# Delta-rule attention: 31 of 49 taps as diagonal products, the first inversion level solved directly, key ahead of query

### Which function is being tuned?

```python
q = short_conv_silu(x @ Wq, conv_q_w)      # 4 taps per channel; k and v likewise
beta = sigmoid(x @ Wb)
q, k = l2norm(q), l2norm(k); v = v * beta; kb = k * beta
# delta rule: A = strictly lower part of kb k^T, X = (I + A)^-1
u = X @ v;  delta_out = (q k^T, lower) @ u
# multi-scale convolution of v_direct along the sequence: 3, 15 and 31 taps per channel
outs = [dwconv_causal(v_direct, w) for w in (ms_w3, ms_w15, ms_w31)]
ms_out = (concat(outs) @ kernel_mix_w) @ channel_mixer_w
gate = concat([x, mean|ms_out|, mean|delta_out|, mean|v_direct|])
hdn = gelu(gate @ fusion_w1 + fusion_b1)
wts = softmax(hdn @ fusion_w2 + fusion_b2)            # 3 weights per head
o = wts0 * ms_out + wts1 * delta_out + wts2 * v_direct
return rmsnorm(o) * o_norm_w @ Wo                     # added to x
```

### What was edited?

- GpSimd multiplies the identity by each of the 31 taps of two channel groups, which gives 62 diagonal matrices of 128 x 128 in SBUF (`diag`); TensorE multiplies them with shifted windows of `vpad` and adds up in one PSUM bank. The 62 products are put between the steps of the inversion. The 18 taps of the other two scales stay on VectorE.
- Level 0 is no longer made by products: XT is the identity less the masked A, and X its transpose.
- ScalarE, not VectorE, copies BX to Y; the next BX waits for X alone, and the next X Y for XT; the last level makes XT only.
- Key and value come first; query's short convolution goes to GpSimd, and its activation, norm, turning and the product with the key are done inside the loop.
- The eight products of `xn` with the fusion's first weights are made at level 1, into a bank opened by a product with zeros; Gelu and the second fusion product go chunk by chunk; the mean sizes are reduced branch by branch; loads are ordered and waited for in four groups, two of them issued by ScalarE.

```diff
+DIAG_AT = (0, 16, 31, 47, 62)
...
+    diag = sb("diag", [P, DC, TAPS[2], P])
...
+            e.dma_start(wqkv[:, K], chunked(w["Wk"])).then_inc(sem("k_weights"), 16)
+            e.dma_start(short[:], w["short"]).then_inc(sem("short_loaded"), 16)
+            e.dma_start(taps[2][:], w["ms31"]).then_inc(sem("taps_loaded"), 16)
+            e.dma_start(wb[:], chunked(w["Wb"])).then_inc(sem("beta_weights"), 16)
+            for t, src in loop_loads:
+                e.dma_start(t, src).then_inc(sem("loop_weights"), 16)
+            for t, src in last_loads:
+                e.dma_start(t, src).then_inc(sem("weights"), 16)
...
+            def spread_taps(g):
+                first, last = DIAG_AT[g], DIAG_AT[g + 1]
+                c, at = divmod(first, TAPS[2])
+                n = last - first
+                e.tensor_tensor(diag[:, c, at:at + n, :], ident[:].unsqueeze(1).broadcast_to([P, n, P]),
+                                taps[2][:, c, at:at + n].unsqueeze(2).broadcast_to([P, n, P]),
+                                ALU.mult).then_inc(sem("diag_made"), 1)
+
+            e.wait_ge(sem("taps_loaded"), 16)
+            spread_taps(0)
+            e.wait_ge(sem("short_loaded"), 16)
+            e.wait_ge(sem("pre_copied"), 3)
+            for j in range(4):
+                src = pre[:, Q, :, j:j + P]
+                over = short[:, Q, :, j:j + 1].broadcast_to([P, DC, P])
+                if j == 0:
+                    link(e.tensor_tensor(conv[:, Q], src, over, ALU.mult))
+                else:
+                    link(e.tensor_tensor(tapped[:], src, over, ALU.mult))
+                    link(e.tensor_tensor(conv[:, Q], conv[:, Q], tapped[:], ALU.add))
+            e.nop().then_inc(sem("q_convolved"), 1)
+            for g in range(1, 4):
+                spread_taps(g)
...
+            def spread(first, last):
+                for k in range(first, last):
+                    if k in DIAG_AT:
+                        e.wait_ge(sem("diag_made"), DIAG_AT.index(k) + 1)
+                    c, j = divmod(k, TAPS[2])
+                    t = e.matmul(bank[5][:, c * P:(c + 1) * P], diag[:, c, j, :], vpad[:, c, j:j + P],
+                                 start=j == 0, stop=j == TAPS[2] - 1)
+                return t
...
+            e.wait_ge(sem("k_weights"), 16)
+            project_turned(e, bank[2], wqkv[:, K], xnT).then_inc(sem("qkv_made"), 1)
+            e.wait_ge(sem("v_weights"), 16)
+            project_turned(e, bank[3], wqkv[:, V], xnT).then_inc(sem("qkv_made"), 1)
+            e.wait_ge(sem("q_weights"), 16)
+            project_turned(e, bank[1], wqkv[:, Q], xnT).then_inc(sem("qkv_made"), 1)
...
+            e.wait_ge(sem("vpad_made"), 1)
             e.wait_ge(sem("branch_copied"), 1)
-
-            for out, a, b in ((2, kT, kbT), (6, kT, qT)):
-                for h in range(NH):
-                    r, c = half(h)
-                    t = e.matmul(bank[out + h % 2][:, (h // 2) * P:(h // 2 + 1) * P], a[r, c, :], b[r, c, :],
-                                 start=True, stop=True)
-                t.then_inc(sem("products"), 1)
-            for level in range(LEVELS):
-                e.wait_ge(sem("B_masked"), level + 1)
+            spread(0, 6)
+            e.wait_ge(sem("first_XT"), 1)
+            for h in range(NH):
+                t = e.transpose(bank[1][:, h * P:(h + 1) * P], XT[:, h, :], ident[:])
+            t.then_inc(sem("first_X_turned"), 1)
+            spread(6, 10)
+
+            for level in range(1, LEVELS):
+                if level == 1:
+                    e.wait_ge(sem("first_B_masked"), 1)
+                    e.wait_ge(sem("first_X_copied"), 1)
+                else:
+                    e.wait_ge(sem("X_updated"), level - 1)
                 for h in range(NH):
                     t = e.matmul(bank[4][:, h * P:(h + 1) * P], BT[:, level % 2, h, :], X[:, h, :], start=True, stop=True)
                 t.then_inc(sem("BX_made"), 1)
-                e.wait_ge(sem("BX_copied"), level + 1)
-                for h in range(NH):
-                    t = e.matmul(bank[1][:, h * P:(h + 1) * P], XT[:, h, :], Y[:, h, :], start=True, stop=True)
-                t.then_inc(sem("XBX_made"), 1)
+                if level == 1:
+                    spread(10, 16)
+                elif level == 2:
+                    e.wait_ge(sem("q_activated"), 1)
+                    for c in range(DC):
+                        t = e.transpose(bank[6][:, c * P:(c + 1) * P], act[:, Q, c, :], ident[:])
+                    t.then_inc(sem("q_turned"), 1)
+                    spread(16, 21)
+                elif level == 3:
+                    spread(26, 32)
+                elif level == 4:
+                    e.wait_ge(sem("q_rows"), 1)
+                    turn_chunks(e, ident, bank[6], nat[:, Q].rearrange("p a b -> p (a b)")).then_inc(sem("q_rows_turned"), 1)
+                    spread(37, 42)
+                elif level == 5:
+                    spread(47, 54)
+                else:
+                    spread(54, 62).then_inc(sem("long_made"), 1)
+                e.wait_ge(sem("BX_copied"), level)
+                if level > 1:
+                    e.wait_ge(sem("XT_updated"), level - 1)
+                if level < LAST:
+                    for h in range(NH):
+                        t = e.matmul(bank[1][:, h * P:(h + 1) * P], XT[:, h, :], Y[:, h, :], start=True, stop=True)
+                    t.then_inc(sem("XBX_made"), 1)
                 for h in range(NH):
                     t = e.matmul(bank[0][:, h * P:(h + 1) * P], Y[:, h, :], XT[:, h, :], start=True, stop=True)
                 t.then_inc(sem("XBXT_made"), 1)
-            e.wait_ge(sem("X_updated"), LEVELS)
-            for h in range(NH):
-                t = e.matmul(bank[4][:, h * HW:(h + 1) * HW], XT[:, h, :], vb[:, h, :], start=True, stop=True)
-            t.then_inc(sem("u_made"), 1)
+                if level == 1:
+                    e.wait_ge(sem("loop_weights"), LOOP)
+                    e.matmul(bank[7][:], nothing[:, 0:P], nothing[:], start=True, stop=False)
+                    for oc in range(HC):
+                        for c in range(DC):
+                            e.matmul(bank[7][:, oc * P:(oc + 1) * P], fw1[:, c, oc * P:(oc + 1) * P], xnT[:, c, :],
+                                     start=False, stop=False)
+                elif level == 2:
+                    spread(21, 26)
+                elif level == 3:
+                    spread(32, 37)
+                elif level == 4:
+                    spread(42, 47)
+                elif level == 5:
+                    e.wait_ge(sem("qT_copied"), 1)
+                    for h in range(NH):
+                        r, c = half(h)
+                        t = e.matmul(bank[2 + h % 2][:, (h // 2) * P:(h // 2 + 1) * P], kT[r, c, :], qT[r, c, :],
+                                     start=True, stop=True)
+                    t.then_inc(sem("loc_made"), 1)
 
             e.wait_ge(sem("weights"), ALL)
+            e.wait_ge(sem("loc_copied"), 1)
             e.wait_ge(sem("ms_made"), 1)
+            e.wait_ge(sem("long_copied"), 1)
             for unit in range(12):
                 h, j, scale, chunk, side = unit // 3, unit % 3, unit // 4, unit // 2 % 2, unit % 2
                 rows, c = half(h)
                 t = e.matmul(bank[2][rows, c * P:(c + 1) * P], mix[:, side, j, :], ms[:, scale, chunk, :],
                              start=j == 0, stop=j == 2)
             t.then_inc(sem("mixed"), 1)
+            e.wait_ge(sem("XT_updated"), LAST)
+            for h in range(NH):
+                t = e.matmul(bank[4][:, h * HW:(h + 1) * HW], XT[:, h, :], vb[:, h, :], start=True, stop=True)
+            t.then_inc(sem("u_made"), 1)
+            e.wait_ge(sem("mixed_copied"), 1)
+            project_rows(e, bank[3][:, 0:D], mixedT, mixer).then_inc(sem("ms_out"), 1)
...
-                    e.matmul(bank[7][:, oc * P:(oc + 1) * P], fw1[:, c, oc * P:(oc + 1) * P], xnT[:, c, :],
-                             start=c == 0, stop=False)
-                t = e.matmul(bank[7][:, oc * P:(oc + 1) * P], fw1b[:, oc * P:(oc + 1) * P], absT[:], start=False, stop=True)
+                t = e.matmul(bank[7][:, oc * P:(oc + 1) * P], fw1b[:, oc * P:(oc + 1) * P], absT[:],
+                             start=False, stop=oc == HC - 1)
             t.then_inc(sem("hid_made"), 1)
-            e.wait_ge(sem("hid_done"), 1)
-            project_rows(e, bank[0][:, 0:G], hid, fw2, HC).then_inc(sem("logits_made"), 1)
+            for c in range(HC):
+                e.wait_ge(sem("hid_done"), c + 1)
+                t = e.matmul(bank[0][:, 0:G], hid[:, c, :], fw2[:, c, :], start=c == 0, stop=c == HC - 1)
+            t.then_inc(sem("logits_made"), 1)
...
+            e.wait_ge(sem("first_X_turned"), 1)
+            e.copy(flat(X), bank[1][:]).then_inc(sem("first_X_copied"), 1)
+
+            for level in range(1, LEVELS):
+                e.wait_ge(sem("BX_made"), level)
```

(197 more changed lines are left out.)

95 lines of the change are left out of this document (32 added, 63 removed).

### What does the profiler show before the change?

One profiled execution on the slowest core, in us unless ns is written; L12 is line 12 of the kernel. 1 busy time (PEld: TensorE's weight loads), 2 busy tenths in 40 slices (PEclk: granted clock), 3 DMA queues, 4 the chain that ended last, 5 costly groups with the idle time before them and its releaser, 6 DMA issues. The chain is left out here.

```text
span 2524.0 us, 67781 instructions
## 1 busy us (share of the span) xinstructions
PE 2276.3 (90%) x26335; PEld 1850.0 (73%) x26335; DVE 1704.4 (68%) x4080; ACT 1485.1 (59%) x2976; POOL 408.0 (16%) x347
## 2 busy tenths in 40 slices
PE   6999999778999999998567899999975999999949
PEld 5888888676777777776543788888854788888738
DVE  5777777437888888887743577777744677777632
ACT  3666666535777777776113366666642666666621
POOL 3222221002212212120000122222102222222000
PEclk9999999888999999999557899999976999999959
DMA  6776676265443443431113766766614766767426
GB/s 137 121 121 119 120 122 106 49 204 149 112 120 92 120 105 103 125 85 42 30 60 107 143 97 117 119 114 118 103 29 110 139 121 119 122 119 121 64 84 209
DMA packets 150490, 277.47 MB, mean 110 GB/s; under 512 B 32654, under 2 KB 70367, under 8 KB 150251
## 3 DMA queue, kind: packets, MB, share of 16 engines
q1 hardware_dynamic: 150252, 274.13, 52.8%
HBM read 118.86 MB, written 0.33 MB: 47 GB/s over the span
## 5 line engine op out<-in xcount | busy, mean ns | idle before, releaser
L1132 DVE TENSOR_REDUCE L3x_tops<-L3x_m_bank 128x1 f32<-128x448 f32 x448 | 262.6, 618 | 126.6 <-PE L3x_m_bank L904 124.3
L1132 DVE TENSOR_REDUCE L2x_tops<-L2x_m_bank 128x1 f32<-128x448 f32 x448 | 262.6, 618 | 123.2 <-PE L2x_m_bank L904 120.8
L454 ACT ACTIVATE L1x_prob<-L1x_p_s,L1x_neg_max 128x512 f32<-128x512 f32 (+1 forms) x400 | 274.9, 687 | 119.4 <-DVE L1x_neg_max L565 116.6
L1132 DVE TENSOR_REDUCE L0x_tops<-L0x_m_bank 128x1 f32<-128x448 f32 x448 | 262.4, 618 | 122.3 <-PE L0x_m_bank L904 120.2
L560 DVE CUSTOM_DVE_ANT_0 L1x_p_s<-L1x_p_s,L1x_mask 128x512 f32<-128x512 f32 (+1 forms) x400 | 273.4, 684 | 37.8 <-PE L1x_p_s L320 32.6
L1037 ACT ACTIVATE L2x_prob<-L2x_s_bank 128x512 f32<-128x512 f32 x448 | 219.4, 542 | 94.3 <-PE L2x_s_bank L915 92.9
L1037 ACT ACTIVATE L0x_prob<-L0x_s_bank 128x512 f32<-128x512 f32 x448 | 219.4, 542 | 91.8 <-PE L0x_s_bank L915 90.6
L1037 ACT ACTIVATE L3x_prob<-L3x_s_bank 128x512 f32<-128x512 f32 x448 | 219.4, 542 | 90.8 <-PE L3x_s_bank L915 89.5
L329 PE MATMUL L1x_p_t<-net_ident,L1x_prob 128*128 128x128 f32 x1568 | 239.7, 274 | 11.7 <-ACT L1x_probT L175 11.6
L329 PEld LDWEIGHTS L1x_p_t<-net_ident,L1x_prob 128*128 128x128 f32 x1568 | 192.9, 141 | 49.7 <-ACT L1x_probT L175 13.5
L320 PE MATMUL L1x_p_s<-L1x_k_stack,L1x_q_stack 96*128 96x512 f32 (+1 forms) x400 | 182.7, 458 | 1.8 <-DVE L1x_q_stack L544 1.8
(11 more groups left out here) (720 smaller groups left out, 4494.6 us busy)
## 6 DMA issues: line engine op xcount, KB each, us to landing
L0x_k_stack<-L0x_kT SPq DMA_DIRECT2D x336, 112.0 KB, 4.0
L2x_k_stack<-L2x_kT SPq DMA_DIRECT2D x336, 112.0 KB, 4.0
L3x_k_stack<-L3x_kT SPq DMA_DIRECT2D x336, 112.0 KB, 4.0
L1x_k_stack<-L1x_kT SPq DMA_DIRECT2D x288, 128.0 KB, 2.4
L3f_w<-in_L_ffn_w SPq DMA_DIRECT2D x16, 1024.0 KB, 9.3
L0x_ctx<-in_ctxT SPq DMA_DIRECT2D x14, 896.0 KB
L2x_ctx<-in_ctxT SPq DMA_DIRECT2D x14, 896.0 KB
L3x_ctx<-in_ctxT SPq DMA_DIRECT2D x14, 896.0 KB
```

What stands on the lines that cost most here:

```text
L454: e.activation(prob[:, h % P_RING, 0:nk], p_s[h % S_RING][:, 0:nk], ACT.Exp, bias=neg_max[:, odd, h:h + 1]).then_inc(sem("exped"), 1)
L1132: e.tensor_reduce(tops[:, b % 2, h, half:half + 1], m_bank[n % RING][:, 0:HALF], AX, ALU.max).then_inc(sem("m_free"), 1)
```

### How fast was the old version?

| | us |
|---|---|
| median of 3 runs | 2513.3 (2511.05 to 2516.91) |
| the profiled execution's own time | 2525.92 |
| its span in the trace | 2524.0 |
| TensorE busy in the span | 2276.3 (90%) |
| VectorE busy | 1704.4 (68%) |
| ScalarE busy | 1485.1 (59%) |
| GpSimd busy | 408.0 (16%) |
| the module `L1a`, first to last instruction | 1193.98 to 1310.3 |
| its inversion loop, first BX to last subtraction | 1222.2 to 1280.6 |

### What was predicted before the run?

Only the attention module changes and a barrier closes it, so what its own chain saves, the kernel saves: 8.4 (level removed) + 6 (preparation) + 8.5 (other levels) + 6.8 (tail) = 30 us, giving 2483 us, between 2471 and 2500.

### Faster or slower?

Change in run time: -1.2%.

| | before | after |
|---|---|---|
| median, us | 2512.63 (2511.05 to 2516.91, 4 runs) | 2487.36 (2471.89 to 2493.68, 4 runs) |
| profiled execution: own time, span | 2525.92, 2524.0 | 2485.25, 2483.4 |
| TensorE busy, mean clock in the span | 2276.3, 0.926 | 2250.2, 0.943 |
| attention module, its first instruction to the next module's first | 117.4 | 90.9 |
| of it: preparation, to the first BX of the loop | 28.2 | 36.5 |

The kernel is faster: ratio 0.9879, 95% interval 0.9847 to 0.9912, so 25 us less by the medians. The two spans differ by 40.6 us, but only 26.5 of that lies in the module that was changed. The rest is in modules with the same instructions, which differ by a few us from one execution to the next (the kernel before, run again beside the experiments, lay between 2497 and 2533 us).

The account below looks back on a forecast made before the run.

Parts of the forecast that it names:

- The loop: Attention module's loop: one level removed, 8.4 us, and the remaining six at 41.5 us against 50, 8.5 us less.
- one level less: Attention module's loop: the change removes one of seven levels, 59/7 = 8.4 us.
- a clock that rises because TensorE no longer idles: Loop: TensorE hardly idles, so its clock rises during level 1; levels 2 to 5 then take 6.4 us or less.
- 12 us for it: Loop, level 1: some 12 us, with the clock expected to rise during it.
- 0.29 us a product: TensorE's cost of a product at the high clock, against 0.47 at the low one.
- The preparation: Before the loop: key ahead of query and one convolution less on VectorE bring the first product some 6 us earlier.
- priced the diagonals at 18 us: GpSimd's 62 diagonals, 7936 elements at 2.25 ns each, take 18 us and end near 1221, ahead of their use.
- counter-case: Loop's clock stays low, levels take 10 to 14 us, slowed GpSimd holds back query and diagonals: 2519 us; slower 0.02.
- The tail: After the loop: eight fusion products leave, 3.8 us; finer steps and partly higher clock give about 3; together 6.8 us.
- 3.8 saved: Tail: eight fusion products leave it, saving 3.8 us.

### Why was the prediction right in its sum and wrong in its parts?

The forecast was 2483 us, 30 us less; measured were 2487.4, 25 less. It added up gains in the three stretches of the attention module, and each was off.

**The loop: 16.9 us expected, 25.8 measured. This is the main cause of the gain.** It went from 58.4 us for seven levels to 32.6 for six. The forecast had the mechanism: one level less, and TensorE as the limit at a clock that rises because TensorE no longer idles. It mis-sized two terms. It let the clock rise during level 1 (12 us for it), but the diagonal products and transposes ahead of the loop had already done that, and the clock was 1.00 from the first BX on, with level 1 at 7.06 us. With only 4 of the 62 diagonal products left, TensorE was busy for 3.66 instead of 5.92 us of the 6 ahead of that BX, level 1 ran at 0.50 and took 12.0 us, what the forecast had for it. The row from which the forecast took that a TensorE that never idles has the clock at 1.00 does not say when it rises; the same view has a stretch just ahead of it, as busy, at 0.50:

```profile
1326.00:1328.00 2.00, 2.00 (x4) 0.97 (x4) 0.00 (x0) 0.00 (x0) 0.00 (x0) 0.50 1.06 371
```

And it charged 0.29 us a product, read from a group of four with its filling and draining (1.16 us), where products that follow each other without a gap cost 0.22; so a level took 5.1 us and not 6.

That clock and relief of VectorE both had to come was shown on the kernel before. Its ring of BX, copy, two products and two subtractions took about 8.4 us a level at a clock of 0.58; with 30 of the 31 longest taps left out, 18.5 us of work taken off VectorE, its loop lost only 2.1 us. With twelve products a level whose results nobody reads, put where TensorE waits, the clock rose to 0.97 and the loop lost 6.6 us, until VectorE was the limit at about 7.5 us a level. With both it lost 13.7 us, at 5.75 a level where no tap was left. From there to the changed kernel's 32.6 it is 12.1 us: 5.75 for the seventh level at that pace, and 6.4 more. Of those, 4.7 are what that kernel's first three levels took above 5.75 each, with the clock low at first and the 19 other taps crowded into them; the rest goes with the changed level of 5.1 us (ScalarE's copy beside VectorE, BX waiting for X alone), which was not taken apart further. The diagonal products do not hold the clock up: with 4 of the 62 left it was 0.99 in levels 2 to 5. The section on the clock gate of the Trainium skill's page "TensorE: Matmul & The Clock Gate" has the two levels, 1.2 and 2.4 GHz, and ties them to how busy the engine was; the traces here agree, with 2.07 and 1.16 us for the same four products.

**The preparation: 6 us saved expected, 8.3 lost measured. This step was wrong.** The forecast gave the 6 us without a sum, and of GpSimd it asked only whether its work would be ready. It priced the diagonals at 18 us, ended them near 1221 us and called them ahead of their use. The end was right (1220.5, and no product waited for them), though by luck: they took 14.2 us and began 1.2 us later. But it was not the question. The forecast's own counter-case had GpSimd slowed beside a busy VectorE, and the cost fell the other way: an instruction of VectorE that met one of GpSimd's products of 3.5 us waited for its end. Value's last six taps took 11.75 us instead of 1.91 and key's first two 3.14 instead of 0.48, 12.5 us more in all. With the same diagonals built by 32 short instructions value's six took 4.40 us, the first product of the loop came 9.6 us earlier and the module went from 90.9 to 81.5; with the diagonals filled by memsets, which read nothing, the module took 81.3. One and the same squaring of key on VectorE took 2.93 us where it met a product of GpSimd, and 0.42 us beside the memsets. The section "Who interferes with whom" of the Trainium skill's page "SBUF — State Buffer" says that a VectorE instruction with two SBUF inputs contends with a GpSimd instruction that reads SBUF and not with one that only writes it, and that the ports the two share are an exclusive lock; the traces here agree, with these two times.

Even so the preparation took 26.9 us with the short instructions and 26.8 with the memsets, 1.3 us less than the 28.2 of before and not 6. With the short instructions the product of key and weighted key, from which A comes, began 1.4 us earlier than before, counted from the module's start (21.9 instead of 23.3 us); GpSimd still held value's taps for 2.5 us. From that product to the first BX it was 5.0 us, before 4.9: the subtraction, the four transposes, the copy of X and the ten diagonal products now ahead of the loop take as long as what they replaced. Where the rest of the 6 us was meant to come from, neither the forecast nor a run says.

**The tail: 6.8 us expected, 9.2 measured to the module's last instruction (29.8 to 20.6 us).** From its start to the fusion's products it went from 9.0 to 5.6 us (mixing at the higher clock and ahead of u, mean sizes reduced early). The fusion's first products, up to the first Gelu, went from 7.6 to 2.5 us, for which the forecast had 3.8 saved; 1.28 us of the 2.5 are a table load of ScalarE, which in the kernel before was over when these products began. Gelu and logits went from 3.1 to 2.4. Softmax to the end is the same, 10.0 us. Part of the gain seems to be the clock alone: in the kernel before with twelve unread products a level in its loop and its tail unchanged, the tail took 3.1 us less, though two traces of an unchanged tail at a clock of 0.56 to 0.58 differ by 1.2.

That the sum came out was luck. Two gains taken 11.3 us too small stood against a miss of 14.3 us in the preparation, 6 us of gain that did not come and 8.3 of loss that was not seen: 16.9 + 6.8 + 6 = 29.7 forecast, 25.8 + 9.2 - 8.3 = 26.7 measured in the module's own instructions.

### What carries over to other kernels?

When a change moves work to GpSimd, look at what VectorE does in those microseconds, not only at whether the work is ready in time; if VectorE has instructions with two SBUF inputs there, or TENSOR_SCALARs (the first of key's two took 2944 ns beside a product), cut GpSimd's work into instructions no longer than the wait you can bear (here from 3.5 to 0.7 us, for a module 9.4 us shorter). In a ring of TensorE and another engine at the low clock, price each step at both clocks and find the limit at each: relief of the second engine may be worth little until the clock is up (2.1 us here), and the clock less than it could be until the engine is relieved (6.6 us, and 13.7 with both). Useful products can raise the clock before the ring starts if they stand ahead of it: here level 1 took 7.06 us with ten of them there, and 12.0 with one.

### What did the hardware show that was not expected?

- Beside GpSimd products of 2048 and 1920 elements VectorE's 128 x 128 instructions took up to 3692 ns instead of about 350, and ended about 0.14 us after the product; beside ones of 256 elements they took up to 878 ns.
- GpSimd's product of a broadcast identity and broadcast taps cost 1.8 ns an element in instructions of 2048 (3.6 us), and 2.7 ns in instructions of 256 (680 ns) beside a busy VectorE.
- Not all of it is reading. Where memsets filled the diagonals, instructions of VectorE with two SBUF inputs ran beside them at their usual 0.42 us. But one with a single SBUF input, the TENSOR_SCALAR that adds 1e-6 to four sums a row, took 1.30 us instead of 0.17 and ended 0.02 us after the memset that was under way. The first TENSOR_SCALAR of key's convolution, which met the end of an earlier memset, took 466 ns instead of about 280 and ended 0.08 us after it.

```profile
1202.56 5.10 POOL L1782 MEMSET L1a_diag<- 128x1920 f32 x3 [0.15 <-POOL L1a_conv L1795]
...
1204.72 1.30 DVE L2047 TENSOR_SCALAR L1a_ss<-L1a_ss 128x4 f32<-128x4 f32 x1
```

- In the kernel before, products whose results nobody reads cost nothing on balance where TensorE waited: 76 more of them, and the loop 6.6 us shorter.
